# Loads of four units in even and odd partition halves, ring of three, instead of loads of two units, ring of four

**Profile.** The page is one execution under the profiler, slowest core; times in us unless marked ns, Lnnn a source line. Parts: engine busy times, 40 slices in busy tenths (PEclk is TensorE's granted clock), DMA queues, the critical chain, the costliest instruction groups (busy, mean ns, idle before and its releaser), DMA issues.

```text
span 722.0 us, 36745 instructions
## 1 busy us (share of the span) xinstructions
PE 533.6 (74%) x16384; PEld 520.3 (72%) x16384; DVE 482.9 (67%) x1016; ACT 405.5 (56%) x1017; POOL 0.2 (0%) x4
## 2 busy tenths in 40 slices
PE   5876876777777776877878678686786766777765
PEld 5876876767677776877868678576786766777765
DVE  3686766668666676675767757577585766757665
ACT  3565655556555565564656646465474655645554
POOL 0000000000000000000000000000000000000000
PEclk9999999999999999998999999999999999999999
DMA  9999999999999999999999999999999999999995
GB/s 371 428 415 427 433 427 432 426 428 429 429 427 431 428 429 429 428 429 429 427 432 428 429 431 428 429 431 429 428 429 429 429 428 430 428 430 428 429 427 224
DMA packets 23660, 304.73 MB, mean 422 GB/s; under 512 B 4320, under 2 KB 4320, under 8 KB 5024
## 3 DMA queue, kind: packets, MB, share of 16 engines
q1 hardware_dynamic: 23072, 303.55, 98.9%
q10 hardware_dynamic: 576, 1.05, 0.4%
HBM read 268.44 MB, written 36.14 MB: 422 GB/s over the span
## 4 chain that ended last, share of the span: by engine, by line
DMA 78%; PE 19%; issue 1%; DVE 1%; SPq 0%; DVEq 0%
DMA x<-x_t 78%; PE gram L105 19%; DVE packed L120 0%; SPq L177 0%; DVE packed L122 0%; DVEq L67 0%; DVE whole L120 0%; SPq L184 0%; SPq L183 0%
## 5 line engine op out<-in xcount | busy, mean ns | idle before, releaser
L105 PE MATMUL gram<-x 128*64 128x64 f32 x16384 | 533.6, 229 | 181.1 <-DMA x<-x_t 153.4
L105 PEld LDWEIGHTS gram<-x 128*64 128x64 f32 x16384 | 520.3, 144 | 194.2 <-DVE packed L122 172.9
L120 DVE COPY packed<-gram 32x512 f32<-32x512 f32 x504 | 343.3, 681 | 230.7 <-PE gram L105 223.1
L120 ACT COPY packed<-gram 32x512 f32<-32x512 f32 x504 | 291.2, 578 | 306.0 <-PE gram L105 303.1
L122 DVE COPY packed<-gram 32x192 f32<-32x192 f32 x504 | 170.1, 337 | 0.0
L122 ACT COPY packed<-gram 32x192 f32<-32x192 f32 x504 | 154.3, 306 | 0.0
L120 DVE COPY whole<-gram 32x512 f32<-32x512 f32 x8 | 5.4, 681 | 2.5 <-PE gram L105 2.5
L120 ACT COPY whole<-gram 32x512 f32<-32x512 f32 x8 | 4.6, 578 | 3.5 <-PE gram L105 3.5
L120 ACT ACT_TABLE_LOAD x1 | 1.3, 1283 | 0.8 <-PEq L245 0.8
L245 POOL MEMSET const-bfloat16-1.0<- 128x1 bf16 x1 | 0.1, 102 | 0.0
L245 POOL MEMSET const-uint8-127<- 128x1 uint8 x1 | 0.1, 102 | 0.0
## 6 DMA issues: line engine op xcount, KB each, us to landing
x<-x_t SPq DMA_DIRECT2D x126, 2048.0 KB, 17.8
dots<-packed SPq DMA_DIRECT2D x60, 304.0 KB, 13.7
dots<-packed SPq DMA_DIRECT2D x60, 240.0 KB, 16.8
x<-x_t SPq DMA_DIRECT2D x4, 1024.0 KB, 11.0
whole_dots<-whole ACTq DMA_DIRECT2D x4, 256.0 KB, 7.1
dots<-packed SPq DMA_DIRECT2D x4, 152.0 KB, 15.1
dots<-packed SPq DMA_DIRECT2D x4, 120.0 KB, 16.8
dots<-packed SPq DMA_DIRECT2D x4, 76.0 KB, 2.5
```

Of the source, the lines that this page charges most:

```text
L105: last = nc.tensor.matmul(own, x[:, b, cols], x[:, b, cols], start=True, stop=True)
L120: done = copy(to[:, 0:FOURS, :, :], dots)
```

**Old kernel.**

| what | before |
|---|---|
| median of three runs | 723.99 us (723.74 to 724.19) |
| profiled execution, its own time | 723.84 us |
| its span | 722.0 us |
| busy: PE, DVE, ACT | 533.6, 482.9, 405.5 us |
| moved | 304.73 MB, mean 422 GB/s |
| of it read from HBM, written | 268.44 MB, 36.14 MB |
| loads of 2048 KB, issue to landing | x126, median 17.8 us |
| stores of 304 KB and 240 KB, issue to landing | x60 each, median 13.7 and 16.8 us |

**Computes.**

```python
# r_x: (16384, 32, 128) float32
def reference(x):
    dot = jnp.einsum('bnd,bmd->bnm', x, x)     # per sample: 32 x 32 dot products
    iu, ju = jnp.triu_indices(32, k=1)
    return dot[:, iu, ju]                      # (16384, 496)
```

**Change tried.** A load is now four units, and its rows in HBM are 32 KB a partition. It is issued as two transfers, one for the even and one for the odd partitions (64 rows of 32 KB, 2 MB each), both counted by one semaphore, which TensorE awaits once for four units. The ring holds three such loads (12 units, 96 KB a partition; before 64 KB). TensorE's loop has 12 units, after a first four outside the loop. The first and the last load are issued by units (128 rows of 8 KB, 1 MB). The eight stores of a group go two behind each half of the next two loads. SyncE's loop is unrolled.

```diff
-UNITS_PER_LOAD = 2
+UNITS_PER_LOAD = 4
+HALVES = 2
-LOAD_RING = 4
+LOAD_RING = 3
-TURNS = UNITS // RING
+TURNS = (UNITS - UNITS_PER_LOAD) // RING
-STORES_PER_LOAD = 2
+STORES_PER_PART = 2
...
+            for u in range(UNITS_PER_LOAD):
+                pe.wait_ge(first_loaded[u], 16)
+                dots(RING - UNITS_PER_LOAD + u, u)
             with pe.Fori(0, TURNS) as turn:
                 for b in range(RING):
-                    load, unit = divmod(b, UNITS_PER_LOAD)
+                    part, unit = divmod(b, UNITS_PER_LOAD)
                     if unit == 0:
-                        pe.wait_ge(x_loaded[load], turn * 16 + 16)
-                    elif load in second_loaded:
-                        pe.wait_ge(second_loaded[load], turn * 16 + 16)
...
+                        pe.wait_ge(x_loaded[part], turn * (HALVES * 16) + HALVES * 16)
+                    elif part == LOAD_RING - 1:
+                        pe.wait_ge(later_loaded[unit - 1], turn * 16 + 16)
+                    dots(b, turn * RING + UNITS_PER_LOAD + b)
...
+            def load_half(part, n, half):
+                sp.dma_start(place(part)[half::HALVES, :], x_t[n, half::HALVES, :]).then_inc(x_loaded[part], 16)
...
+            def wait_free(n):
                 sp.wait_ge(dots_ready, (n - LOAD_RING + 1) * UNITS_PER_LOAD)
...
+            for u in range(UNITS_PER_LOAD):
+                load_unit(0, u, first_loaded[u])
+            for n in range(1, LOAD_RING):
+                for half in range(HALVES):
+                    load_half(n - 1, n, half)
+            for n in range(LOAD_RING, LOADS):
+
+                group, other = divmod(n - LOAD_RING - 1, LOADS_PER_GROUP)
+                wait_free(n)
+                parts = HALVES if n < LOADS - 1 else UNITS_PER_LOAD
+                for part in range(parts):
+                    if n < LOADS - 1:
+                        load_half((n - 1) % LOAD_RING, n, part)
...
+                    behind = other * HALVES + part
+                    if behind == 0:
+                        wait_copied(sp, FIRST_UNITS + group * UNITS_PER_GROUP)
+                    for q in ORDER[behind * STORES_PER_PART:(behind + 1) * STORES_PER_PART]:
...
```

More of the change, by code:

```diff
@@ L74, in pairwise_dots_kernel @@
         gram = ctx.enter_context(nc.psum_tensor("gram", [PARTITIONS, SLOTS, UNIT_DOTS], fp32))
+        first_loaded = [sem(f"first_loaded{u}") for u in range(UNITS_PER_LOAD)]
         x_loaded = [sem(f"x_loaded{b}") for b in range(LOAD_RING)]
-        second_loaded = {b: sem(f"second_loaded{b}") for b in (0, LOAD_RING - 1)}
+        later_loaded = [sem(f"later_loaded{u}") for u in range(1, UNITS_PER_LOAD)]
         dots_ready = sem("dots_ready")
@@ L90, in _, with dots @@
         def _(pe):
+            def dots(b, units):
+                for n in range(COPIERS):
+                    pe.wait_ge(copied[n], units + 1)
+                for t in range(TILES_PER_UNIT):
+                    for half in range(TILE_COLS // PAIR_COLS):
+                        cols = slice(t * TILE_COLS + half * PAIR_COLS, t * TILE_COLS + (half + 1) * PAIR_COLS)
+                        own = gram[half * PAIR_COLS:(half + 1) * PAIR_COLS, b % SLOTS, t * PAIR_COLS:(t + 1) * PAIR_COLS]
+                        last = nc.tensor.matmul(
+                            own, x[:, b, cols], x[:, b, cols], start=True, stop=True)
+                last.then_inc(dots_ready, 1)
+            for u in range(UNITS_PER_LOAD):
+                pe.wait_ge(first_loaded[u], 16)
+                dots(RING - UNITS_PER_LOAD + u, u)
             with pe.Fori(0, TURNS) as turn:
                 for b in range(RING):
-                    load, unit = divmod(b, UNITS_PER_LOAD)
+                    part, unit = divmod(b, UNITS_PER_LOAD)
                     if unit == 0:
-                        pe.wait_ge(x_loaded[load], turn * 16 + 16)
-                    elif load in second_loaded:
-                        pe.wait_ge(second_loaded[load], turn * 16 + 16)
[L99 to L107, removed]
+                        pe.wait_ge(x_loaded[part], turn * (HALVES * 16) + HALVES * 16)
+                    elif part == LOAD_RING - 1:
+                        pe.wait_ge(later_loaded[unit - 1], turn * 16 + 16)
+                    dots(b, turn * RING + UNITS_PER_LOAD + b)
         def in_group(buffer, tiles, rows, n):
@@ L175, in _, with place, load_unit @@
         def _(sp):
[L176 to L184, removed]
+            def place(part):
+                return x[:, part * UNITS_PER_LOAD:(part + 1) * UNITS_PER_LOAD, :].rearrange("p u c -> p (u c)")
+            def load_half(part, n, half):
+                sp.dma_start(place(part)[half::HALVES, :], x_t[n, half::HALVES, :]).then_inc(x_loaded[part], 16)
+                if part == LOAD_RING - 1 and half == 0:
+                    for u in range(1, UNITS_PER_LOAD):
+                        sp.sem_inc(later_loaded[u - 1], 16)
+            def load_unit(n, u, loaded):
+                sp.dma_start(x[:, RING - UNITS_PER_LOAD + u, :],
+                             x_t[n, :, u * UNIT_COLS:(u + 1) * UNIT_COLS]).then_inc(loaded, 16)
             def store(first, tiles, buffer, q):
@@ L190, in store @@
                 sp.dma_start(to.rearrange("(p c) -> p c", p=ROWS), windows).then_inc(stored[buffer], 16)
-            def load_free(n, b, in_parts=False):
+            def wait_free(n):
                 sp.wait_ge(dots_ready, (n - LOAD_RING + 1) * UNITS_PER_LOAD)
[L195 to L226, removed]
+            for u in range(UNITS_PER_LOAD):
[3 more added lines that the diff above has]
+                    load_half(n - 1, n, half)
@@ new lines, in _ @@
+            for n in range(LOAD_RING, LOADS):
[5 more added lines that the diff above has]
+                        load_half((n - 1) % LOAD_RING, n, part)
+                    elif part == 0:
+                        load_unit(n, part, x_loaded[LOAD_RING - 1])
+                        sp.sem_inc(x_loaded[LOAD_RING - 1], 16)
+                    else:
+                        load_unit(n, part, later_loaded[part - 1])
+                    behind = other * HALVES + part
+                    if behind == 0:
+                        wait_copied(sp, FIRST_UNITS + group * UNITS_PER_GROUP)
+                    for q in ORDER[behind * STORES_PER_PART:(behind + 1) * STORES_PER_PART]:
+                        if group == 0:
+                            store(0, FIRST_TILES, 1, q)
+                        else:
+                            store(FIRST_TILES + (group - 1) * TILES_PER_GROUP, TILES_PER_GROUP, (group - 1) % PACKS, q)
```

**After the run.** New time over old: 1.0064, so slower.

The changed kernel takes 728.87 us (median of six, 726.8 to 730.47), the kernel before 724.09 us in the same comparison: ratio 1.0064, 95% interval 1.0051 to 1.0077. It is slower by 4.8 us. Its times spread over 3.7 us, those of the kernel before over 1.2 us.

The account below looks back on a forecast made before the run. The prediction took the transfers to bound the kernel, time being bytes over rate plus the two ends. It summed 724.0 - 4.3 (larger rows) + 2.3 (end), with nothing for queue depth, to 722.0 us, range 713 to 733.

Parts of the forecast that it names:

- What bounds the kernel: Whole kernel: transfers bound it, engines busy in every slice but the last at 427 to 433 GB/s; time is bytes over rate.
- The queue never ran dry before: Main queue: eight units in flight or in use instead of six, release after every fourth unit; expected to bring nothing.
- Larger rows raise the rate: Loads of x: nearly all 16 KB rows become 32 KB, mean loads rate rises from 431 to about 434 GB/s, saving 4.3 us.
- The end gives back 2 to 3 us: End of TensorE's work: eight units at about 1.95 us each end near 717.7 us; 2.3 us in the sum.
- The way to the other side: Transfers: every-second-partition rows feed 16 engines less evenly, rate 428 to about 422 GB/s, adding 10 us, end 736; slower: 0.33.

**Why the prediction was wrong.**

The forecast was 722.0 us and faster; measured are 728.87 us and slower by 4.8 us. That this lies between the 713 and 733 us named is owed to the width of that range: the step that made the kernel slower stood in the sum at nothing.

The main cause: a load now counts as landed only when all four of its units are there, so TensorE starts later, takes four units in one go (7.7 to 10.3 us) and frees a place late; the fastest of the 16 transfer engines then run almost dry. With rows of 16 KB, and awaiting four units as one, the kernel took 731.17 us; awaiting them two by two, and nothing else changed, it took 723.74 us, as the kernel before (724 us). With matmuls made light (bf16, on the upper half of each word of x), the changed kernel took 717.83 us, 11.0 us less, where the same edit took 4.3 us from the kernel before.

- *What bounds the kernel.* That transfers bound it was right: with matmuls made light the kernel before gained only 4.3 us. Two readings behind it were loose, without effect on the sum: not every slice but the last had 427 to 433 GB/s (the first had 371, the third 415), and 512 of the 16,640 rows of x had 8 KB, not 16.
- *The queue never ran dry before, so its new depth and release change nothing.* This step failed: it put at nothing a term that was worth 7.4 us with rows of 16 KB (731.17 - 723.74). It counted units and left out that TensorE now waits for four units as one. Eight units in flight instead of six look like more reserve, but what counts is what the fastest of 16 engines has left when a place is freed. In the changed kernel that is 0.9 to 2.6 us when the first load of each of the last four groups is let go, against 3.2 to 4.3 us before, and there the rate falls to 380 to 404 GB/s for 16 to 22 us at a time. Packet time above the commonest duration of each size rises from 3.6 to 11.1 us an engine.
- *Larger rows raise the rate and save 4.3 us.* This was nearly right for the rate, and too high for the time. A packet of 32 KB takes 1213 ns against 2 x 611, 0.7% less. With light matmuls, where nothing runs dry, the changed kernel was 3.3 us ahead of the kernel before when 299 of 301.9 MB had moved, but only 1.0 us at the last of x, for which the slowest engine decides, and 1.7 us in time. The changed kernel itself gained 2.1 us between 113 and 519 us, and then lost more than that.
- *The end gives back 2 to 3 us, since eight units follow without a stop.* Seen as forecast (16.7 us of matmuls, where the kernel before had 7.7), and later still (to 724.2, not 717.7 us), but it cost little: from the last packet of x to the end 11.4 us, against 10.8 before, so the term was 0.6 us instead of 2.3. Loading the last eight units one by one ended the matmuls 6.9 us earlier and left the time at 729.31 us; in that profile 7.8 us lie behind the last matmul, where the changed kernel has 4.5. Why that stretch is longer is open.
- *The way to the other side: rows on every second partition feed the engines unevenly, 10 us.* The rate did fall, but not for this: with all 128 partitions and 16 KB rows the loss stayed (731.17 us).

Put together for the profiled executions: x is complete 6.1 us later, the end adds 0.6 us, and the spans differ by 6.7 us (the medians by 4.8). Of the last unit of x, 15 of the 16 landings are there 4.5 us later (711.2 against 706.7 us), the last 6.1 us later (717.8 against 711.7): so some 1.6 us lie with the slowest engine. How the 4.5 us divide between stretched packets and idle engines is not settled. Nor is why some packets stretch a few us behind the dry moment, just ahead of a group's first stores (530 to 533 us), and once at 87 to 90 us with 11 us of work left.

**What to carry to other kernels.**

In a transfer-bound loop, look at how much work the fastest transfer engine has left when a place is freed, not at how many buffers there are. Larger loads should not make the consumer wait for larger pieces; if the shape of a transfer needs all pieces at once, the consumer's time for the whole load comes off what the transfers have left. A busy share near 1 doesn't say that the engines are fed: compare the rate in short windows, and packet durations of one size.

**What the runs showed of the hardware.**

One of the 16 engines can fall behind steadily (the landings do not tell which, or whether it is always the same): the landings of one 2 MB load of the kernel before, from the second to the last, spread over 2.3 us near its start (place freed at 76 us) and over 6.7 us near its end (656 us). The lag is not there with every kernel: with light matmuls the spread for the same load is 2.9 us. Of the last unit of x, the first 15 landings are there at 706.7 us with either kind of matmul, the last at 707.1 us with light matmuls and at 711.7 us without. So the 4.3 us that the light matmuls bring the kernel before lie mostly with one engine. Why it lags is open. With four units at a time TensorE mostly idles 2 to 5 us between, and the granted clock falls (0.83 to 0.93 in six of the eight windows shown first, 1.00 in the two others): the same 256 instructions took 7.68 us after short idle times and 9.23 to 10.33 us after many of the long ones. With light matmuls the mean clock of the changed kernel was 0.59 of full speed, close to the lower level (1.2 of 2.4 GHz), and it was still the fastest kernel of all.
